# Tanh layer of a graph network: the destination half of the vector messages is summed per node, index loads get semaphores of their own, transfers of 125 partitions are cut into 112 and 13

### What is the reference?

```python
xv = concat([x[edge_src, 8:].reshape(E, 8, 3), x[edge_dst, 8:].reshape(E, 8, 3)], axis=1)   # 16 vectors an edge
h = 2**0.5 * relu(emb @ W1 / 10**0.5)                         # 16 hidden features
w = (h @ W2 / 4).reshape(E, 7, 16, 8)
s_out, g_out = ...                                            # scalars and gates, from xs, xv, the edge direction and w
v_out = ... einsum('eui,euw->ewi', xv, wd) ...                # a part with the edge direction, and a weighted sum of the 16 vectors
ftr = concat([1.593 * tanh(s_out), (1.593 * tanh(g_out)[:, :, None] * v_out).reshape(E, 24)], axis=1) * norm[:, None]
return segment_sum(ftr, edge_dst, num_segments=N)
```

### What does the change do?

The vector weights of the 8 destination vectors no longer meet their vectors edge by edge. An edge's destination vectors are the node's own, so the 64 weights (8 x 8) times the gate are summed per node as 64 further message columns (message 96 wide instead of 32), and `window_sums` multiplies the sums with the node's vectors once, in four parts of 25 node columns. VectorE's product in the loop covers the source half only, in three instructions for a whole group; ScalarE copies the destination half out of PSUM; the five weight matmuls of a group write one buffer of two banks instead of alternating between two.

Index loads (`idx`) of three layers count on semaphores `idx_in` and are issued first; the gathers wait for these alone. The first layer's gathered rows have four buffers instead of two. Plain transfers of 125 partitions are issued as one of 112 and one of 13.

```diff
+SUM1, MSG1 = 64, 96
+def start_halves(eng, out, in_, sem):
+    for a, b in ((0, 112), (112, NP)):
+        eng.dma_start(out[a:b], in_[a:b]).then_inc(sem, 16)
...
-            sp.dma_start(vec[:], a["unit_in"]).then_inc(vec_in, 16)
+            start_halves(sp, vec[:], a["unit_in"], vec_in)
...
# window_sums, layer 1
+            for c in range(PARTS):
+                if c >= 2:
+                    pe.wait_ge(taken, c - 1)
+                for j in range(PJ):
+                    bank, at = j // 7, j % 7 * 64
+                    last = nc.tensor.matmul(p_part[:, c % 2, bank, at:at + 64], nodes[0:SUM1, :, c * PJ + j], a["ident"][0:SUM1, 0:SUM1],
+                                            start=True, stop=True)
+                last.then_inc(turned, 1)
+            for c in range(PARTS):
...
+                    last = nc.tensor.matmul(p_part[:, c % 2, bank, at:at + D], nodes[SUM1:MSG1, :, c * PJ + j], a["ident"][SUM1:MSG1, SUM1:MSG1],
...
+            for c in range(PARTS):
+                dve.wait_ge(turned, c + 1)
+                for bank in range(4):
+                    for k in range(3):
+                        last = vec.tensor_mul(mix[c % 2][...], p_part[...], spread(ends[...], [NP, j1 - j0, 8, 8], 2))
...
+                vec.tensor_reduce(mixed_sum[c % 2][:], mix[c % 2][:].rearrange("p j k (w u) -> p j k w u", u=8), AX.X, ALU.add).then_inc(mixed, 1)
...
# window_pass_0
-        rows = [sb(f"rows{s}", [P, T, D]) for s in range(2)]
+        rows = [sb(f"rows{s}", [P, T, D]) for s in range(UNROLL)]
...
+                    sp.dma_start(idx[s][:], pick(a["src"], k)).then_inc(idx_in[s], 16)
                     free(sp, msg_ready, g, UNROLL)
                     free(sp, w.hot_ready, g, UNROLL)
-                    sp.dma_start(idx[s][:], pick(a["src"], k)).then_inc(loaded[s], 16)
...
-                    free(pool, msg_ready, g, 2)
+                    free(pool, msg_ready, g, UNROLL)
                     pool.nop(nofuse=True)
-                    arrived(pool, loaded, g, LOADS)
+                    arrived(pool, idx_in, g, 16)
...
# window_pass_1
-        p_wv = [ps(f"p_wv{s}", [P, P])[:] for s in range(2)]
+        p_wv = ps("p_wv", [P, T * P])
...
-                dve.wait_ge(wv_ready, g.times(T, t + 1))
-                if t == 0:
-                    free(dve, redv_ready, g, 1)
-                vec.tensor_mul(prodv[:, t, :].rearrange("p (k w u) -> p k w u", w=8, u=16),
-                               spread(p_wv[b].rearrange("p (w u) -> p w u", u=16), [P, 3, 8, 16], 1),
-                               spread(v16[g.slot(UNROLL)][:, t, :, :].rearrange("p u k -> p k u"), [P, 3, 8, 16], 2)).then_inc(wv_used, 1)
+
+            def vector_products(g):
+                done(dve, wdst_ready, g)
+                free(dve, redv_ready, g, 1)
+                for k in range(3):
+                    last = vec.tensor_mul(prodv[:].rearrange("p t (k w u) -> p k t w u", k=3, w=8)[:, k], p_src,
+                                          spread(v16[g.slot(UNROLL)][:, :, 0:8, k], [P, T, 8, 8], 2))
+                last.then_inc(wv_used, 1)
+                done(dve, wv_used, g)
+                free(dve, vsum_ready, g, 1)
+                vec.tensor_reduce(redv[:], prodv[:].rearrange("p t (o u) -> p t o u", u=8), AX.X, ALU.add).then_inc(redv_ready, 1)
...
+                    vec.tensor_mul(msg[s2][:, :, 0:SUM1].rearrange("p t (w u) -> p t w u", u=8), wdst[s2][:].rearrange("p t (w u) -> p t w u", u=8),
+                                   spread(gate[s2][:, :, 8:16], [P, T, 8, 8], 3)).then_inc(msg_ready, 1)
                 if g := at(3):
                     tile_products(g, 4)
-                    dve.wait_ge(wv_used, g.times(T, T))
-                    free(dve, vsum_ready, g, 1)
-                    vec.tensor_reduce(redv[:], prodv[:].rearrange("p t (o u) -> p t o u", u=16), AX.X, ALU.add).then_inc(redv_ready, 1)
+                    vector_products(g)
...
# ScalarE, between the one-hot and the copy of xt
+                if g := at(3):
+                    done(act, wv_ready, g)
+                    free(act, msg_ready, g, 2)
+                    nc.scalar.copy(wdst[g.slot(2)][:], p_dst).then_inc(wdst_ready, 1)
...
# TensorE
-                wait_count(pe, wv_used, g.times(T, t - 1))
-                nc.tensor.matmul(p_wv[b], he[g.slot(UNROLL)][:, t * P:(t + 1) * P], wv[:], start=True, stop=True
-                                 ).then_inc(wv_ready, 1)
+            def vector_weights(g, t0, t1):
+                if t0 == 0:
+                    free(pe, wv_used, g, 1)
+                    free(pe, wdst_ready, g, 1)
+                for t in range(t0, t1):
+                    last = nc.tensor.matmul(p_wv[:, t * P:(t + 1) * P], he[g.slot(UNROLL)][:, t * P:(t + 1) * P], wv[:], start=True, stop=True)
+                if t1 == T:
+                    last.then_inc(wv_ready, 1)
...
                     contract(g, 1)
                     expand(g, 3)
+                    vector_weights(g, 1, 2)
                     contract(g, 2)
+                    vector_weights(g, 2, 3)
                     expand(g, 4)
+                    vector_weights(g, 3, T)
                     contract(g, 3)
```

More of the change, by code:

```diff
@@ L184, in _ @@
             sp.wait_ge(v_step, 4)
-            sp.dma_start(a["unit"], vec[:]).then_inc(unit_out, 16)
+            start_halves(sp, a["unit"], vec[:], unit_out)
             sp.wait_ge(zero_out, n)
-            sp.wait_ge(unit_out, 16)
-            sp.wait_ge(x_in, 16)
+            sp.wait_ge(unit_out, 32)
+            sp.wait_ge(x_in, 32)
         @block.scalar
@@ L292, in _ @@
                 pool.wait_ge(v, steps[0])
-                pool.dma_start(a["split"][layer][0:N, :].rearrange("(p j) d -> p (j d)", p=NP),
-                               parts[:]).then_inc(split_out, 16)
-                pool.wait_ge(split_out, 16)
+                start_halves(pool, a["split"][layer][0:N, :].rearrange("(p j) d -> p (j d)", p=NP), parts[:], split_out)
+                pool.wait_ge(split_out, 32)
             if layer in (0, 1, 3):
-                pool.memset(a["acc_t"][0:D, :], 0.0).then_inc(acc_zero, 1)
+                pool.memset(a["acc_t"][0:MSG1 if layer == 1 else D, :], 0.0).then_inc(acc_zero, 1)
             pool.wait_ge(v, steps[0])
@@ L302, in _ @@
                 out, held = a["out"], x
-            pool.dma_start(out, held[:]).then_inc(out_done, 16)
-            pool.wait_ge(out_done, 16)
+            start_halves(pool, out, held[:], out_done)
+            pool.wait_ge(out_done, 32)
     sem.clear()
@@ L794, in _ @@
         def _(sp):
-            sp.dma_start(dst[:].rearrange("p g e -> p (g e)"), a["dst"].rearrange("(p g) q t -> p (g q t)", p=NP)).then_inc(dst_in, 16)
-            sp.dma_start(row[:].rearrange("p g e -> p (g e)"), a["dst_row"].rearrange("(p g) e -> p (g e)", p=NP)).then_inc(dst_in, 16)
+            start_halves(sp, dst[:].rearrange("p g e -> p (g e)"), a["dst"].rearrange("(p g) q t -> p (g q t)", p=NP), dst_in)
+            start_halves(sp, row[:].rearrange("p g e -> p (g e)"), a["dst_row"].rearrange("(p g) e -> p (g e)", p=NP), dst_in)
             sp.wait_ge(heads_ready, 1)
@@ L1007, in window_sums @@
         sem = a["sems"][layer]
-        p_all = ctx.enter_context(nc.psum_tensor(f"f{layer}_sums", [NP, NJ * D], F32))
-        turned, copied = sem("turned"), sem("copied")
+        PARTS, PJ = 4, NJ // 4
+        p_all = ctx.enter_context(nc.psum_tensor(f"f{layer}_sums", [NP, NJ * D], F32)) if layer != 1 else None
+        p_part = ctx.enter_context(nc.psum_tensor(f"f{layer}_part", [NP, 2, 4, 512], F32)) if layer == 1 else None
+        turned, copied, taken, mixed, added = (sem(n) for n in ("turned", "copied", "taken", "mixed", "added"))
@@ L1010, in window_sums @@
+        if layer == 1:
+            mix = [ctx.enter_context(nc.sbuf_tensor(f"f{layer}_mix{s}", [NP, PJ, 3, 64], F32)) for s in range(2)]
+            mixed_sum = [ctx.enter_context(nc.sbuf_tensor(f"f{layer}_mixed{s}", [NP, PJ, 3, 8], F32)) for s in range(2)]
         block = ctx.enter_context(nc.Block())
+        rows = D if layer != 2 else 3 * D
+        nodes = a["acc_t"][:, 0:N].rearrange("d (p j) -> d p j", j=NJ)
         @block.tensor
         def _(pe):
-            rows = 3 * D if layer == 2 else D
@@ L1015, in _ @@
[L1015 to L1018, removed]
+            if layer != 1:
+                for j in range(NJ):
+                    last = nc.tensor.matmul(p_all[:, j * D:(j + 1) * D], nodes[0:rows, :, j], a["stack_d"][0:rows, :], start=True, stop=True)
+                last.then_inc(turned, 1)
+                return
@@ new lines, in _ @@
+            for c in range(PARTS):
[5 more added lines that the diff above has]
+                                            start=True, stop=True)
+                last.then_inc(turned, 1)
+            for c in range(PARTS):
+                pe.wait_ge(taken, PARTS - 1 + c if c < 2 else PARTS + c - 1)
+                for j in range(PJ):
```

(83 more changed lines are left out.)

49 lines of the change are left out of this document (27 added, 22 removed).

### What does the profiler show before the change?

One profiled execution on the slowest core, in us unless ns is written; L12 is line 12 of the kernel. 1 busy time (PEld: TensorE's weight loads), 2 busy tenths in 40 slices (PEclk: granted clock), 3 DMA queues, 4 the chain that ended last, 5 costly groups with the idle time before them and its releaser, 6 DMA issues. The chain is left out here.

```text
span 17121.1 us, 402197 instructions
## 1 busy us (share of the span) xinstructions
PE 12048.8 (70%) x107892; PEld 8933.3 (52%) x107892; DVE 13411.0 (78%) x28508; ACT 7114.4 (42%) x21970; POOL 10233.0 (60%) x11420
## 2 busy tenths in 40 slices
PE   1455555555517888888888888886738888888888
PEld 0444444444415555555555555554426666666666
DVE  4666666666629999999999999991039999999998
ACT  0444554445414444444444444440013333333333
POOL 3666666666606666666666666660017777767775
PEclk8666667666658888889998888888969999999999
DMA  2555555555531111111111111117931111111111
GB/s 82 96 100 100 100 99 100 100 99 100 99 109 31 30 30 29 30 30 30 30 30 30 30 29 30 30 28 281 409 142 24 23 23 23 23 23 23 23 23 23
DMA packets 2485621, 1153.44 MB, mean 67 GB/s; under 512 B 2058513, under 2 KB 2419838, under 8 KB 2481389
## 3 DMA queue, kind: packets, MB, share of 16 engines
q1 hardware_dynamic: 2148986, 930.33, 22.7%
q0 software_dynamic: 336528, 221.78, 9.2%
HBM read 767.02 MB, written 383.38 MB: 67 GB/s over the span
## 5 line engine op out<-in xcount | busy, mean ns | idle before, releaser
L1261 POOL DMA_INDIRECT w_rows<-table,w_idx x9375 | 8942.7, 954 | 3632.0 <-issue 2761.9
L1557 PE MATMUL w_p_w<-w_w,w_ht 128*128 128x256 f32 x12500 | 2939.9, 391 | 529.5 <-DVE w_prodv L1499 528.5
L1557 PEld LDWEIGHTS w_p_w<-w_w,w_ht 128*128 128x128 f32 x12500 | 2375.6, 194 | 1048.7 <-DVE w_prodv L1499 713.6
L1243 PE MATMUL w_p_deg<-w_hot_lo,w_hot_row 128*128 128x196 bf16 x6250 | 1806.2, 337 | 1500.9 <-DVE w_hot_lo L1201 1466.9
L1765 DVE TENSOR_TENSOR w_prod<-w_p_xe,w_he 128x512 f32<-128x512 f32 x3125 | 2114.3, 677 | 159.3 <-PE w_p_xe L1892 130.4
L1086 ACT ACTIVATE w_dist<-row_iota,w_negrel 128x32 f32<-128x32 f32 x9375 | 2180.4, 315 | 20.6 <-DMA w_pair<-pair_cols 20.6
L1226 ACT CAST w_counts<-w_p_count 128x784 bf16<-128x784 f32 x1875 | 1246.1, 706 | 2133.0 <-PE w_p_count L1244 2080.3
L1770 DVE TENSOR_TENSOR w_prodv<-w_p_wv,w_v 128x384 f32<-128x384 f32 x3125 | 2053.1, 657 | 0.0
L1528 ACT ACTIVATE w_ht<-w_p_h 128x640 f32<-128x640 f32 x1250 | 811.7, 701 | 2583.9 <-PE w_p_h L1549 2575.3
L1244 PE MATMUL w_p_count<-w_hot_lo,w_hot_row 128*128 128x196 bf16 x6250 | 1814.0, 336 | 0.0
L1243 PEld LDWEIGHTS w_p_deg<-w_hot_lo,w_hot_row 128*128 128x128 bf16 x6250 | 831.8, 133 | 1631.1 <-issue 1507.0
(11 more groups left out here) (201 smaller groups left out, 18489.7 us busy)
## 6 DMA issues: line engine op xcount, KB each, us to landing
counts<-w_counts SPq DMA_DIRECT2D x1250, 245.0 KB
d_rows<-counts SPq DMA_DIRECT2D x388, 784.0 KB
w_rows<-table,w_idx POOLq DMA_INDIRECT x9375
w_rel_row<-rel_row SPq DMA_DIRECT2D x625, 120.0 KB
w_edge<-e SPq DMA_DIRECT2D x625, 80.0 KB
w_idx<-src SPq DMA_DIRECT2D x1875, 2.5 KB
w_negrel<-negrel SPq DMA_DIRECT2D x1875, 2.5 KB
w_nodes<-split SPq DMA_DIRECT2D x1875, 2.0 KB
```

The lines of the kernel that those rows point to most:

```text
L1243: nc.tensor.matmul(p_deg[:], hot_row[s2][:, b, :], hot_lo[s2][:, b, :], start=False, stop=False, skip_group_check=True)
L1261: pool.indirect_dma_start(out=rows[:, t, :], out_offset=None, in_=table[0:N, :], in_offset=bass.IndirectOffsetOnAxis(ap=idx[:, t:t + 1], a ...
L1557: last = nc.tensor.matmul(p_w[:, t * 256:(t + 1) * 256], ht[g.slot(2)][:, k, t * P:(t + 1) * P], w2[:, k, :], start=k == 0, stop=k == 1)
```

### How long did it take before?

| | us |
|---|---|
| median of 3 runs | 17127.12 |
| the profiled execution's own time | 17122.67 |
| its span in the profile | 17121.1 |

### What happened to the run time?

Change in run time: -4.3%.

The changed kernel takes 16,376.57 us (median of 8 runs), against 17,122.29 us of the kernel before beside it: a ratio of 0.9566, 95% interval 0.9555 to 0.9576. The profiled execution took 16,347.2 us; its span is 16,345.5 us.

A forecast was written before the change was run, and what follows sets the result against it. The prediction took VectorE as pacing the tanh layer before and GpSimd after the change. From 17127 us it took 930 (tanh layer), 200 (first layer) and 120 (transfers), added 90 (closing sums): about 15,970 us, range 15,600 to 16,400.

The forecast's parts named there:

- VectorE was the limit in the tanh layer before, and halving its products would bring it to 8.2 us a group: Tanh layer: VectorE, busy 5918 of 6100 us, sets about 10.2 us a group; halved products leave VectorE alone 8.2 us.
- GpSimd then becomes the limit at 8.4 us, hence 8.75 us a group and 930 us in all: Tanh layer: GpSimd's 8.4 us chain plus handover, TensorE close behind at 8.1 us, gives 8.75 us a group, 930 us less.
- The first layer gets 200 us from own index semaphores and four row buffers: First layer: GpSimd waits 400 us over 625 groups for unneeded loads; half of it, 200 us, returns.
- The 112+13 transfers save 120 us: Boundary stages: transfers issued as 112 and 13 partitions shorten them by perhaps 120 us.
- The closing sums cost 90 us: End of the tanh layer: 200 small matmuls and VectorE mixing add 90 us.
- The last layer gains little: Last layer: VectorE is busy 4055 of 4450 us, so little is gained; no size given.
- The way to be slower: Tanh layer: single product buffer stalls TensorE's ordered stream, group stays 10.2 us, total 17,200 us; chance of slower 0.03.
- The tanh term: Tanh layer: 1.5 us less a group, 930 us over 625 groups.

### Why was the prediction right in direction and range, and wrong in its terms?

**Outcome.** Forecast were 15,970 us, range 15,600 to 16,400; measured are 16,376.57 us, faster and 23 us inside the range. The main cause of the gain is the tanh loop: taking the destination half out of VectorE's products shortens a group from 10.25 to 9.50 us, 464 of the 775.6 us between the two spans. No run put that half back by itself; that it is VectorE's work follows from the rows. Before, VectorE stood idle 0.03 us in a group without slow matmuls, and GpSimd waited for loads 1.8 us in 97 groups, so the index semaphores had nothing to give there. In the changed kernel, leaving out 1.16 us more of VectorE's products took a group from 9.50 to 8.30 us, with the clock's part in it.

**VectorE was the limit in the tanh layer before, and halving its products would bring it to 8.2 us a group: right.** It is busy 3428.01 of 4000 us, 8.14 us a group, after 9.9. The parts were a little larger than estimated: products of 0.581 us instead of 0.5, a message product of 0.579 instead of 0.45 us, a reduction of 1.153 instead of 1.1 us. Part of that is a slip: at the forecast's own 1.71 ns a column, 320 columns are 0.55 us, for the products and for the message product alike.

**GpSimd then becomes the limit at 8.4 us, hence 8.75 us a group and 930 us in all: this step failed.** GpSimd's part takes 7.92 us, and it stands idle 0.83 us before it in a group of 8.76 us. With two of VectorE's three products left out and GpSimd's work the same, a group took 8.30 us, so GpSimd was not the limit. No single engine's work is. Leaving out four of five weight matmuls of a group on TensorE saved nothing (119 us more). Moving VectorE's addition to the node sums ahead of its reduction, with the same work, saved 629 us: a group fell from 9.50 to 8.55 us, of which about 0.25 us are a shorter loop (8.80 to 8.55) and 0.70 us the clock, told of below. What sets a group is a loop: addition on VectorE, product for scalars and gates on TensorE, tanh on ScalarE, gate on VectorE, expansion on TensorE, tile products, vector products and reduction on VectorE, next addition. At the high clock it takes 8.76 us; that this equals the forecast's figure is chance.

**The mean is 9.50 and not 8.76 us because of TensorE's clock, which the prediction left out.** It added busy times as if each would stay, though the stretch's clock of 0.88 stood in the table before. In the loop TensorE waits 0.62 us a group for the addition, and about half of the groups contain matmuls at 1.2 GHz. With three unused matmuls in that wait the clock went from 0.90 to 1.00, a group to 8.83 us and the time down by 466 us. Those 0.67 us a group are nearly all that the forecast of 930 us missed: 0.67 x 625 is 419 us. Before the change the clock cost less, about 0.4 us a group (9.86 us in groups without slow matmuls, 10.25 us in the mean). So a group at the high clock became 1.06 us shorter (9.86 to 8.80 us), and about 0.3 us of it was given back as time at the low clock (0.39 us a group before, 0.70 after).

The Trainium skill (TensorE: Matmul & The Clock Gate, section What's actually happening) says that the throttled state is the default and activity releases it. The trace agrees: fewer matmuls brought 0.76 of the full clock, more of them 1.00.

**The first layer gets 200 us from own index semaphores and four row buffers: right in kind, half in size.** Measured are 108 us; with that layer alone put back the kernel took 101 us more. The forecast let half of GpSimd's wait for loads disappear. It fell only from 0.64 to 0.53 us a group (199.6 us in 376 groups), because the index load itself is late. That is some 70 us of the 108; whether the four row buffers gave the rest was not tried.

**The 112+13 transfers save 120 us: right in kind, too small.** With whole transfers put back the kernel took 215 us more, and the set-up and the two stretches that hold these transfers took their old times. The forecast had put no rate on them, though the DMA share there (0.31 at 133 GB/s) was to be had from the trace; cut, it rises to 0.98 at 233 GB/s.

The Trainium skill (DMA: Bandwidth & Descriptors, section Why a DMA increments its semaphore by 16 and not by 1) says that a transfer uses the largest number of engines up to 16 that divides the slowest dimension of both its sides. For 125 partitions that is five, for 112 sixteen; the measured 0.31 is five sixteenths, so the trace agrees. The Trainium skill (DMA: Bandwidth & Descriptors, section Rules for kernel authors) advises against two transfers to two halves of the partitions, for the reason that each half already spreads over all 16 engines. Here the whole transfer did not, and the measurement decides for the cut.

**The closing sums cost 90 us: right in kind, twice the size.** They take 95.5 instead of 50.3 us, 45 us more. VectorE begins to mix (10851.91 us) while TensorE's 46 us of matmuls, begun at 10840.18 us, still run.

**The last layer gains little: right** (5 us). **The way to be slower, that the one buffer for the weight products, freed by two engines, stalls TensorE:** it did not come about; VectorE's wait for ScalarE's copy out of that buffer is 52.8 us in 262 groups, 0.2 us each, and TensorE's wait was for another thing, the addition.

The sum of what was measured, by stages: -464 - 108 - 239 + 42 - 7 is -776 us. That the total lies inside the range is luck. The tanh term was 466 us too large, which alone is more than the 430 us from the forecast to the range's upper end, and the first layer's term 92 us too large; transfers that gave 119 us more than priced and closing sums that cost 48 us less brought it back.

What stays open: what holds the loop at 8.55 us once the addition is moved, and what at 8.30 us with one product; no run took GpSimd's or ScalarE's part away. In both GpSimd still stood idle before its part, 0.54 and 0.40 us a group (5500 to 9500 us), and its first product began 0.13 to 0.31 us after a copy on ScalarE that it needs, so it is not shown to be full even there.

### What carries over to other kernels?

When an engine's work is halved, the new time of a group is not the largest busy sum of the others: follow the loop of releases through one group, since a late instruction there can cost more than its length: an addition of 0.18 us, placed behind a reduction that it does not need, cost 0.95 us a group here, most of it by the clock. Look at the granted clock in the same stretch, and at groups with and without slow matmuls apart; a wait of TensorE of 0.62 us in every group went with 0.67 us a group lost by the clock, and moving the release earlier (629 us here) or filling the wait (466 us) brought it back. And look at the DMA share while nothing else runs: at 0.31, cutting transfers of 125 partitions into 112 and 13 was worth 215 us.

### What was not expected of the hardware?

Leaving out work made the kernel slower: without four of five weight matmuls TensorE's granted clock fell from 0.90 to 0.76 and the time rose by 119 us. Three useless matmuls a group made it 466 us faster.

GpSimd's product over the vectors took 1.088 us in the median before and 0.638 us after, unchanged itself. Before, in a group where that product ran from 8002.11 us for 1.13 us, VectorE ran an addition and a subtraction of two SBUF tiles at 8002.22 and 8002.43 us. In the changed kernel these two end before the product begins or overlap it by at most 0.12 us. The Trainium skill (SBUF — State Buffer, section Who interferes with whom) says that a VectorE instruction with two SBUF inputs and a GpSimd instruction that reads SBUF exclude each other. The trace before agrees: in 99 of its groups the product kept its 0.64 to 0.66 us, and there VectorE's addition, begun while the product ran, ended 0.14 to 0.16 us after it, so that it mostly took about 0.72 us instead of 0.28. One of these groups:

```profile
9006.34 0.64 POOL L1715 TENSOR_TENSOR w_dots<-w_v,w_unit 128x240 f32<-128x240 f32 x1 [1.58 <-issue]
...
9006.46 0.67 DVE L1802 TENSOR_TENSOR w_vsum<-w_vout,w_redv 128x120 f32<-128x120 f32 x1
```

No run took such an overlap away by itself.
